# Load order, row-tiled second maxima and halved V, K and Q products in an attention, AdaLN and int8 feed-forward kernel

### Which function is being tuned?

```python
# x (16, 512, 512), mask (512, 512) of bool, H = 16 heads of D = 32, weights 512 x 512
q, k, v = (proj(Wq), proj(Wk), proj(Wv))          # x @ W.T, split by head
scores = einsum('bhsd,bhtd->bhst', q, k) * D ** -0.5
scores = where(mask, -inf, scores)
out = einsum('bhst,bhtd->bhsd', softmax(scores), v).reshape(B, S, E) @ Wo.T
xn = out / sqrt(mean(out * out) + 1e-6) * rms_scale
shift, sc = split(silu(conditioning) @ Wc.T + bc)
lhs = xn * (1 + sc) + shift
lhs_scale = max(amax(abs(lhs), rows), 1e-12) / 127     # rhs_scale likewise, by columns
q_lhs, q_rhs = int8(clip(round(lhs / lhs_scale))), int8(clip(round(rhs / rhs_scale)))
x = x + int32_dot(q_lhs, q_rhs) * lhs_scale * rhs_scale
```

### Which lines change?

The second batch's x is loaded right behind the first stage's inputs, into the slot that the key weights had; then the mask, then the key weights over the first batch's x. The second batch's maxima are taken by pairs of heads with 32-row tiles, on the plain copied key block, and the zero-filled block with its fill and its four copies is gone. V, K and Q products can be issued in two halves (two chunks of four each), with other work between. The orders of all five engines, the order of the shared banks and the split of low parts between VectorE and GpSimd are new; warm-up matmuls are 54 instead of 64; the copies of the feed-forward weights stand earlier.

```diff
--- before.py
+++ after.py
...
 
 EPS, TINY, QMAX = 1e-6, 1e-12, 127.0
 NEG, FLOOR = -1e30, -1e29
-WARM_UP = 64
+WARM_UP = 54
 ROUND = 12582912.0
 
 
...
-        kT_hi = sb("kT_hi", [P, KC, P], F32R, attending)
-        kb = sb("kb", [P, KC, HG, P], F32R, attending)
+        kT_hi = sb("kT_hi", [P, B, KC, P], F32R, attending)
         kT_lo = sb("kT_lo", [P, B, KC, P], F32R, attending)
...
-        SLOT = {"x0": 0, "wq": 1, "wk": 2, "wv": 3, "x1": 0, "wo": 1, "rhs": 2, "x1_again": 0, "wo_spare": 1}
+        SLOT = {"x0": 0, "wq": 1, "x1": 2, "wv": 3, "wk": 0, "wo": 1, "rhs": 0, "x1_again": 2, "wo_spare": 1}
...
-        SELECTED = 2 + HG
-        FILLS = SELECTED + 1
-
-        def product3(out_ap, lhs_hi, lhs_lo, rhs_hi, rhs_lo, before=None):
-
-            for k in range(KC):
+        FILLS = 2 + HG
+
+        ALL, FRONT, BACK = range(KC), range(KC // 2), range(KC // 2, KC)
+
+        def product3(out_ap, lhs_hi, lhs_lo, rhs_hi, rhs_lo, before=None, ks=ALL):
+
+            for k in ks:
                 if before:
                     before(k)
...
-        def keys(pe, b, psum):
+        def keys(pe, b, psum, ks=ALL):
 
             def arrived(k):
                 if b == 0:
                     pe.wait_ge(s_lo["wk"][k], 1)
             last_keys = slice(S - P, S)
-            product3(psum[:, :], lambda k: x_hi(b, k)[:, last_keys], lambda k: x_lo(b, k)[:, last_keys],
-                     lambda k: hi(WK, k), lambda k: lo(WK, k), arrived).then_inc(k_mm, 1)
-
-        def queries(pe, b, c, psum):
+            last = product3(psum[:, :], lambda k: x_hi(b, k)[:, last_keys], lambda k: x_lo(b, k)[:, last_keys],
+                            lambda k: hi(WK, k), lambda k: lo(WK, k), arrived, ks)
+            if ks is not FRONT:
+                last.then_inc(k_mm, 1)
+
+        def queries(pe, b, c, psum, ks=ALL):
 
             def arrived(k):
                 if c == 0:
                     pe.wait_ge(s_lo["x1"][k], 1)
             cols = slice(c * P, (c + 1) * P)
-            product3(psum[:, :], lambda k: hi(WQ, k)[:, cols], lambda k: lo(WQ, k)[:, cols],
-                     lambda k: x_hi(b, k), lambda k: x_lo(b, k), arrived).then_inc(q_mm, 1)
+            last = product3(psum[:, :], lambda k: hi(WQ, k)[:, cols], lambda k: lo(WQ, k)[:, cols],
+                            lambda k: x_hi(b, k), lambda k: x_lo(b, k), arrived, ks)
+            if ks is not FRONT:
+                last.then_inc(q_mm, 1)
 
...
-        def fill_keys(pool):
-
-            nc.gpsimd.memset(kb[:, :, :, :].bitcast(F32), 0.0).then_inc(filled, 1)
 
         def fill_selector(pool):
 
...
             for k in range(KC):
                 for n, src in (("x0", xT_in[0]), ("wq", wqT)):
                     sp.dma_start(raw(n, k), src[k * P:(k + 1) * P, :]).then_inc(s_in[n][k], 16)
+            load(sp, "x1", xT_in[1])
             sp.dma_start(mask8[:, :, :], mask.rearrange("(c p) n -> p c n", p=P)).then_inc(mask_in, 16)
-            load(sp, "wk", wkT)
-            load_by_chunk_over(sp, "x0", "x1", xT_in[1])
+            load_by_chunk_over(sp, "x0", "wk", wkT)
             load(sp, "wv", wvT)
             sp.dma_start(cond_s[:, :], condT).then_inc(small_in, 16)
             sp.dma_start(wc_s[:, :], wcT).then_inc(small_in, 16)
...
                 nc.gpsimd.affine_select(out=m[:, :], in_=m[:, :], compare_op=ALU.not_equal, fill=1.0,
                                         base=0, pattern=[[-1, P]], channel_multiplier=1).then_inc(const_ready, 1)
             fill_selector(pool)
-            fill_keys(pool)
+            split_lo(pool, nc.gpsimd, "x0", 0)
+            split_lo(pool, nc.gpsimd, "x0", 1)
+            split_lo(pool, nc.gpsimd, "wq", 1)
             split_lo(pool, nc.gpsimd, "x0", 2)
+            split_lo(pool, nc.gpsimd, "x0", 3)
             split_lo(pool, nc.gpsimd, "wq", 3)
+            split_lo(pool, nc.gpsimd, "x1", 2)
+            split_lo(pool, nc.gpsimd, "wk", 1)
             split_lo(pool, nc.gpsimd, "wk", 2)
-            split_lo(pool, nc.gpsimd, "x1", 2)
             split_lo(pool, nc.gpsimd, "wv", 0)
-            split_lo(pool, nc.gpsimd, "wv", 3)
+            split_lo(pool, nc.gpsimd, "wv", 2)
             split_lo(pool, nc.gpsimd, "wv", 1)
-            split_lo(pool, nc.gpsimd, "wv", 2)
 
         def setup_scalar(act):
             act.wait_ge(dve_const, 1)
...
             split_hi(act, "wq", 2)
             split_hi(act, "x0", 3)
             split_hi(act, "wq", 3)
-            split_hi(act, "wk", 0)
-            split_hi(act, "wk", 1)
-            split_hi(act, "wk", 2)
             split_hi(act, "x1", 0)
-            split_hi(act, "wk", 3)
             split_hi(act, "x1", 1)
-            q_high(act, 0, 0, bank[4])
-            q_high(act, 0, 1, bank[5])
             split_hi(act, "x1", 2)
             split_hi(act, "x1", 3)
+            split_hi(act, "wk", 0)
+            q_high(act, 0, 0, bank[4])
+            split_hi(act, "wk", 1)
+            q_high(act, 0, 1, bank[5])
+            split_hi(act, "wk", 2)
             q_high(act, 0, 2, bank[6])
             q_high(act, 0, 3, bank[7])
-            keys_high(act, 0, bank[2])
             split_hi(act, "wv", 0)
             split_hi(act, "wv", 1)
             split_hi(act, "wv", 2)
+            split_hi(act, "wk", 3)
             split_hi(act, "wv", 3)
+            keys_high(act, 0, bank[2])
 
         def setup_vector(dve):
             nc.vector.memset(ones_b[:, :], 1.0).then_inc(dve_const, 1)
...
-            split_lo(dve, nc.vector, "x0", 0)
             split_lo(dve, nc.vector, "wq", 0)
-            split_lo(dve, nc.vector, "x0", 1)
-            split_lo(dve, nc.vector, "wq", 1)
             split_lo(dve, nc.vector, "wq", 2)
-            split_lo(dve, nc.vector, "x0", 3)
+            split_lo(dve, nc.vector, "x1", 0)
+            split_lo(dve, nc.vector, "x1", 1)
             for k in range(ST):
                 cast_mask(k)
+            split_lo(dve, nc.vector, "x1", 3)
             split_lo(dve, nc.vector, "wk", 0)
-            split_lo(dve, nc.vector, "wk", 1)
+            q_low(dve, 0, 0, bank[4])
             count_rows()
+            q_low(dve, 0, 1, bank[5])
             sum_rows()
-            split_lo(dve, nc.vector, "x1", 0)
             split_lo(dve, nc.vector, "wk", 3)
-            split_lo(dve, nc.vector, "x1", 1)
             raise_flag()
-            q_low(dve, 0, 0, bank[4])
-            q_low(dve, 0, 1, bank[5])
-            split_lo(dve, nc.vector, "x1", 3)
+            q_low(dve, 0, 2, bank[6])
+            q_low(dve, 0, 3, bank[7])
             select_keys()
             select_sums()
-            keys_low(dve, 0, bank[2])
-            q_low(dve, 0, 2, bank[6])
+            split_lo(dve, nc.vector, "wv", 3)
             gather_keys()
             gather_valid()
-            q_low(dve, 0, 3, bank[7])
+            keys_low(dve, 0, bank[2])
 
         def setup_tensor(pe):
 
...
                     nc.tensor.matmul(bank[4 + c][:, :], hi(WQ, k)[:, cols[c]], x_hi(0, k),
                                      start=(k == 0), stop=False)
                 pe.wait_ge(s_lo["x0"][k], 1)
+                for c in range(KC):
+                    nc.tensor.matmul(bank[4 + c][:, :], hi(WQ, k)[:, cols[c]], x_lo(0, k), start=False, stop=False)
                 pe.wait_ge(s_lo["wq"][k], 1)
                 for c in range(KC):
-                    psum = bank[4 + c][:, :]
-                    nc.tensor.matmul(psum, hi(WQ, k)[:, cols[c]], x_lo(0, k), start=False, stop=False)
-                    last = nc.tensor.matmul(psum, lo(WQ, k)[:, cols[c]], x_hi(0, k),
+                    last = nc.tensor.matmul(bank[4 + c][:, :], lo(WQ, k)[:, cols[c]], x_hi(0, k),
                                             start=False, stop=(k == KC - 1))
                     if k == KC - 1:
                         last.then_inc(q_mm, 1)
...
             first_queries(0)
             first_queries(1)
             first_queries(2)
+            first_queries(3)
             count_mask()
-            first_queries(3)
-            keys(pe, 0, bank[2])
             queries(pe, 1, 0, bank[3])
             pe.wait_ge(q_lo, n4(0, 1))
             queries(pe, 1, 1, bank[5])
+            keys(pe, 0, bank[2])
 
 
         def fast_path():
...
-                def values(b):
-                    psum = place("V", b)
+                def begun(ks, *item):
+                    return bank_of(*item) if ks is BACK else place(*item)
+
+                def values(b, ks=ALL):
+                    psum = begun(ks, "V", b)
 
                     def arrived(k):
                         if b == 0:
                             pe.wait_ge(s_lo["wv"][k], 1)
                     last_keys = slice(S - P, S)
-                    product3(psum[:, :], lambda k: x_hi(b, k)[:, last_keys], lambda k: x_lo(b, k)[:, last_keys],
-                             lambda k: hi(WV, k), lambda k: lo(WV, k), arrived).then_inc(v_mm, 1)
-
-                def next_keys(b):
-                    keys(pe, b, place("K", b))
-
```

(239 more changed lines are left out.)

74 lines of the change are left out of this document (34 added, 40 removed), and 20 rows, old and new, of the table WORK.

### Where does the old version spend its time?

One profiled execution on the slowest core, in us unless ns is written; L12 is line 12 of the kernel. 1 busy time (PEld: TensorE's weight loads), 2 busy tenths in 40 slices (PEclk: granted clock), 3 DMA queues, 4 the chain that ended last, 5 costly groups with the idle time before them and its releaser, 6 DMA issues.

```text
span 131.0 us, 2898 instructions; the slowest of 8 cores (126.8 to 131.0 us)
## 1 busy us (share of the span) xinstructions
PE 115.7 (88%) x836; PEld 78.0 (59%) x836; DVE 96.6 (74%) x200; ACT 76.4 (58%) x129; POOL 52.1 (40%) x66
## 2 busy tenths in 40 slices
PE   5999899686999999999998989999999999959700
PEld 5977677474878877464353544754876787534300
DVE  0448669999898692766567699217998999999940
ACT  4559169954027656862736499867255596996100
POOL 6854432692000800490000035740068954496400
PEclk9999999999599999999999999999999999999996
DMA  2999999992000000000005999000000000004561
GB/s 64 206 307 282 315 305 311 282 338 86 0 0 5 0 0 0 5 3 0 0 6 98 212 289 363 10 5 0 0 0 0 3 0 5 0 3 157 217 232 56
DMA packets 7433, 13.64 MB, mean 104 GB/s; under 512 B 746, under 2 KB 1514, under 8 KB 7412
## 3 DMA queue, kind: packets, MB, share of 16 engines
q1 hardware_dynamic: 7412, 13.39, 34.0%
HBM read 11.29 MB, written 2.11 MB: 102 GB/s over the span
## 4 chain that ended last, share of the span: by engine, by line
PE 49%; DVE 16%; issue 14%; DMA 7%; ACT 5%; SPq 3%; DVEq 1%; POOL 0%; ACTq 0%; POOLq 0%
DMA mask<-in_mask 7%; PE bank L201 7%; PE bank L969 6%; PE bank L202 6%; PE bank L203 6%; PE bank L981 5%; PE bank L924 3%; PE four_banks L947 3%; SPq L552 3%; PE four_banks L911 2%; DVE amax L407 2%; DVE xT L232 2%; PE bank L932 2%; DVE q_parts L523 1%; DVE tiles_over L471 1%
## 5 line engine op out<-in xcount | busy, mean ns | idle before, releaser
L1492 POOL TENSOR_TENSOR O_lo<-stage,O_hi 128x256 fp32r<-128x256 f32 x16 | 12.9, 825 | 21.3 <-ACT O_hi L1159 21.3
L1142 ACT ACTIVATE pr<-four_banks 128x1024 f32<-128x1024 f32 x12 | 11.6, 1022 | 3.5 <-PE four_banks L956 2.8
L1301 DVE TENSOR_REDUCE mx<-four_banks 128x8 f32<-128x1024 f32 x8 | 9.4, 1221 | 4.9 <-PE four_banks L911 4.9
L1310 DVE TENSOR_REDUCE mx<-bank 128x4 f32<-128x512 f32 x16 | 10.2, 679 | 3.8 <-PE bank L924 2.8
L227 ACT ACTIVATE WT<-stage 128x512 fp32r<-128x512 f32 x12 | 9.3, 805 | 4.8 <-DMA stage<-in_L_cond_Wk 3.2
L232 POOL TENSOR_TENSOR WT<-stage,WT 128x512 fp32r<-128x512 f32 x6 | 8.2, 1376 | 6.1 <-ACT WT L227 6.1
L519 ACT ACTIVATE q_parts<-bank 128x512 fp32r<-128x512 f32 x7 | 3.9, 594 | 8.0 <-PE bank L203 8.0
L1150 ACT ACTIVATE stage<-bank 128x512 f32<-128x512 f32 x8 | 4.7, 596 | 6.7 <-PE bank L969 6.7
L232 DVE TENSOR_TENSOR WT<-stage,WT 128x512 fp32r<-128x512 f32 x6 | 5.9, 982 | 3.2 <-ACT WT L227 3.2
L232 POOL TENSOR_TENSOR WT_o<-stage,WT_o 128x512 fp32r<-128x512 f32 x4 | 5.0, 1278 | 8.1 <-ACT WT_o L227 8.1
L232 DVE TENSOR_TENSOR xT<-stage,xT 128x512 fp32r<-128x512 f32 x6 | 5.5, 916 | 3.6 <-ACT xT L227 3.6
(11 more groups left out here) (180 smaller groups left out, 333.1 us busy)
## 6 DMA issues: line engine op xcount, KB each, us to landing
stage<-in_xT SPq DMA_DIRECT2D x8, 256.0 KB, 7.3
stage<-in_x SPq DMA_DIRECT2D x2, 1024.0 KB, 9.9
out<-stage SPq DMA_DIRECT2D x7, 256.0 KB, 2.2
stage<-in_L_cond_Wq SPq DMA_DIRECT2D x4, 256.0 KB, 6.4
stage<-in_L_cond_Wk SPq DMA_DIRECT2D x4, 256.0 KB, 9.9
stage<-in_L_cond_Wv SPq DMA_DIRECT2D x4, 256.0 KB, 7.8
stage<-in_L_cond_Wo SPq DMA_DIRECT2D x1, 1024.0 KB, 10.9
stage<-in_L_ffn_rhs SPq DMA_DIRECT2D x1, 1024.0 KB, 11.0
```

What stands on the lines that cost most here:

```text
L1142: nc.scalar.activation(pr[:, heads, :], four_banks[:, heads, :], ACT.Exp, scale=SCALE).then_inc(a_ex, 1)
L1301: nc.vector.reduce_max(mx[:, :, heads, c].rearrange("p t r -> p r t"), four_banks[:, heads, :].rearrange("p r (t k) -> p r t k", k=P), AX. ...
L1310: nc.vector.reduce_max(mx[:, t, :, c], bank_of("MX", 1, c, t)[:, :].rearrange("p (r k) -> p r k", k=P), AX.X).then_inc(s_mx, 1)
L1492: ns.tensor_tensor(O_lo[:, g, tok], ou(b, g, tok), O_hi[:, g, tok].bitcast(F32), ALU.subtract).then_inc(n_olo, 1)
```

### How long did it take before?

| | |
|---|---|
| time, median of three | 140.76 us (130.76 to 141.9) |
| profiled execution | 132.59 us, its slowest core's span 131.0 us |
| busy share of the span | TensorE 88%, VectorE 74%, ScalarE 58%, GpSimd 40% |
| DMA rate in the loading stretch, 16 to 26 us | 299 GB/s |
| mask | issued at 4.82 us, landed 9.67 us later |
| idle of TensorE ahead of the mask count | 0.4 us |
| one VectorE copy of a feed-forward weight chunk (L350) | 415 ns |
| one VectorE maximum of a bank (L1310) | 679 ns |

### Faster or slower?

The edit cost 10.8% of the run time.

| | before | after |
|---|---|---|
| median | 136.02 us (130.76 to 141.9, four times) | 145.53 us (144.31 to 146.13, four times) |
| ratio | | 1.108 (95% interval 1.077 to 1.140): slower |
| profiled execution, its slowest core's span | 132.59 us, 131.0 us | 145.54 us, 144.0 us |

One thing has to be known to read these numbers: in a part of the executions of this program, of either kernel, a granted clock of 0.81 holds on some or all cores of the chip from about 25 us on (their mean over the span is then 0.78 to 0.84), and the ratio sets the two executions of before without it (130.76 and 131.28 us) against executions of after that have it, because none of after was free of it.

A forecast was written before the change was run, and what follows sets the result against it. TensorE was taken to bound the kernel from about 16 to 98 us, VectorE behind it. Front 3.2, middle 0.2 and tail 1.3 us made 4.7 from 131, less a queueing discount: about 4 us, 127 us, range 124 to 137.

The forecast's parts named there:

- the gain of 3.4 us: Setup and score stretch together: 3.2 us from the first, net 0.2 us from the second.
- The front: Up to the first scores: stalls ended and clock regained, less new waits, 1.6 + 0.9 + 1.7 - 1.0 = 3.2 us gained.
- 1.6 us of waiting for the second x: Setup: TensorE's stall for the last low half of the second batch's x ends by earlier loading, 1.6 us gained.
- 1.7 us of half clock: After the setup stalls: products at 0.43 us return to 0.23 us if TensorE stays fed, 1.7 us gained.
- 0.9 us of waiting for the key block: Before the first maxima: half a key and half a query product fill TensorE's stall, 0.9 us gained.
- the new waits, put at 1.0 us: Setup: allowance for new waits, with mask and key weights landing later, 1.0 us lost.
- The middle: Second batch's maxima: 64 row-tiled products take 2.8 us, not 3.7; 0.7 us of 0.9 goes to moved transposes, net 0.2 us.
- The tail: Last stretch: VectorE loses about 2 us of work, partly hidden by TensorE and other engines, 1.3 us gained.
- The other side: Setup: later mask and key weights delay gather and first key block 3 us, clock falls longer, 134 us; slower: 0.12.

### Why was the prediction wrong?

It said 127 us, within 124 to 137 us, and faster with a chance of 0.66; the kernel took 145.5 us. Two steps failed. Its sum had no term for a granted clock of 0.81 that stays, which is worth some 9 us. And the gain of 3.4 us that it took for front and middle was a loss of 4.6 us on core 6, which kept the full clock.

**The main cause of the measured 10.8% is a granted clock of 0.81 from 25 us on, which every recorded execution of the changed kernel had on at least four cores.** The cores with it took 138.8 to 144.0 us in the profile, the two without it 131.7 and 133.1 us. The kernel before has the same clock in a part of its executions: two of its four times, 140.8 and 141.9 us, lie at 140 to 144 us, where all its executions with this clock on record lie. The prediction knew times of 130.8 to 141.9 us for it and drew from them only a wider range; it did not ask whether the change would shift the mix. Compared within one kind of execution the change costs about 4 us, 3%; the rest of the 14 us is the clock.

**That the new setup makes this clock more frequent is what the record shows on two chips, for variants of the changed kernel.** On one, none of ten executions with the new setup was free of it (28 of 40 core pairs had it, counting cores 0 and 1, 2 and 3 and so on as pairs, since it goes by pairs), and six of sixteen with the old setup were (14 of 64 pairs): three of four with the old setup under the otherwise changed kernel, which then took 135 us, but one of five when the full products were put back too, and two of seven of the kernel before. On a second chip the new orders of the engines, with only the low parts divided as before, were free once in eight times, the old orders under the new loads six times in six and the kernel before ten times in eleven. On a third chip no effect of the setup shows: the kernel before was never free there and had the clock on 22 of 44 core pairs, the changed one with the old warm-up on 18 of 32. The load order alone does not bring it, and GpSimd's larger share is not needed for it. Which part of the new orders of TensorE, ScalarE and VectorE (or the shorter warm-up) does it is open, and so is the mechanism.

The Trainium skill, in "TensorE: Matmul & The Clock Gate", section "Seeing it yourself", describes a limiter that takes a die to 13/16 of the clock once three of its cores run dense matmuls. The 0.81 measured here is that ratio. That a whole die goes together does not agree with this trace: cores 4 and 5 had 0.84 and 0.83 while 6 and 7, of the same die, had 0.97 and 0.96; in 90 executions the clock went by pairs of neighbouring cores without exception. No run showed that many cores dense at once is the trigger here; the new loads with the old engine orders, where six of eight cores stood at half clock for 3 to 7 us between 18 and 26 us, are compatible with it.

**The front: a gain of 3.2 us was forecast, and the first scores came 2.2 to 3.0 us later on the cores at full clock.** The prediction took 1.6 us of waiting for the second x and 1.7 us of half clock as gain, and 0.9 us of waiting for the key block. The first two stand in the trace of the slowest core: of the eight cores of before only that one had the wait and four had the half clock. The first scores came at 44.7 to 45.2 us on the four cores with neither, against 48.5 us on the slowest. Since the slowest core sets the time, removing both could have paid: the four cores with neither ended at 126.8 to 127.4 us, the slowest at 131.0 us. But the other cores had only the 0.9 us to win, and the new waits, put at 1.0 us, took over 2 us on core 6. After the change the first scores came at 47.4 and 47.8 us on the cores at full clock. On core 6 TensorE was busy 0.5 us longer up to there and idle 1.7 us longer, above all by 1.2 us for the mask (0.3 before) and by 1.4 us for a low part made by GpSimd, against 0.2 us won at the key block. On core 7 the new waits are others, 0.8 us for the gather matrix and 0.8 us for a maximum. The setup is not the larger part of this: with it put back the first scores still came at 46.4 to 47.5 us on the four cores without half clock up to there, TensorE being busy 1 us longer than before and waiting 0.5 to 1.2 us for maxima. Most of the delay thus lies in the new order of the fast path, as far as executions on different chips can be compared.

**The middle: pairs are no cheaper, and they wait.** The prediction took 2.8 us for the 64 small products in place of 3.7. A pair of heads, eight products, takes 0.59 to 0.66 us, so eight pairs 4.7 to 5.3 us. Two full products, which do the work of one pair, took 0.66 us in a row in the chain of the kernel before:

```profile
60.01 0.66 PE bank L924 x2
```

The four-wide form takes 0.60 us for sixteen, so the gain of row tiling was in four heads side by side and is lost in pairs. A pair also needs two free banks, and so waits on VectorE: 0.9 and 1.1 us. With the pairs alone put into the kernel before, these waits grew to 4.9 us and the kernel took 139 to 142 us in its faster times, against 130 to 133. The reordered fast path hides most of that, but not all: without half clock the middle, from the first to the last scores, is 38.6 us instead of 37.6 (four cores of two variants), and each stretch at half clock behind such a wait adds 1.6 us. Cores 6 and 7 of the changed kernel had one and two of them, none of the eight cores of before had one there. With full products in the new order and the old setup nothing was won back, the middle was 40.4 to 40.8 us: TensorE waited 1.6 us for the copies of the key block. Whether the half clock comes of the wait itself or of the narrow products beside it stays open, since the run that was to separate the two, with the first pair issued three times over, left the waits as they were.

**The tail: right in kind, half in size.** 1.3 us were forecast from VectorE's lighter load; from the last scores to the end it is 39.1 us instead of 39.7, a gain of 0.6 us.

**The other side was named, but not its size.** The prediction's way to a slower kernel, later mask and key weights with the clock down for longer, was put at 134 us, by the half clock for a few microseconds. The cores at full clock did end at 131.7 and 133.1 us, some 133 to 135 us as a time, but by luck: half of that loss came in the middle, from pairs, where the prediction had a gain. What was not foreseen is a third value of the clock that, once there, holds for the remaining 110 us, about 9 us here.

### What carries over to other kernels?

Read a stall that is to be removed on all cores before it is priced: the slowest core's stall counts only down to the next slowest core, and cores without it pay for every new wait. Row tiles pay by how many run side by side and by how many banks they need at once: count both, and follow the engine that empties the banks. In an eight-core kernel bound by TensorE, compare the granted clocks of all cores over several executions before believing that a fuller TensorE schedule is a faster one, and compare executions with the same clock.

### What did the runs show of the hardware?

- A granted clock of 0.81 begins at 24 to 26 us (15 us on two cores of one run) and holds to the end of the products but for stretches at half clock; a 512-column product then follows after 0.26 us instead of 0.23.
- It goes by pairs of neighbouring cores: in 90 executions of eleven kernels on at least three chips, never one core of a pair alone. One pair of a die can have it and the other not.
- Its share depends on the kernel and on the chip: of the unchanged kernel's times 2 of 7, 10 of 11 and 0 of 11 were free of it on three chips.
- The same waits of about 1 us at the same place were followed by 3 us at half clock on one core and by none on another of the same execution, a difference of 1.6 us.
- An extra wait of TensorE can come with a faster kernel: with 2.3 to 4.4 us of waiting for the mask, six times lay at 136.7 to 137.8 us, while a schedule that waited 0.6 to 2.5 us there took 142.5 to 145.8 us in seven of eight times on that chip.
